# A causal self attention inside a four-level decoder kernel: from one batch at a time to two batches side by side, in two halves

### Which function is being tuned?

```python
h = _rmsnorm(x, attn_norm_w)
qkv = h @ qkv_w + qkv_b                  # 128 -> 1024 + 256 + 256
q = _apply_rope(q, sin, cos)
k = _apply_rope(k, sin, cos)
logits = jnp.einsum('bhqd,bhkd->bhqk', q, k) / math.sqrt(DH)
logits = jnp.where(mask, -jnp.inf, logits)            # j > i
lse = jax.nn.logsumexp(logits, axis=-1, keepdims=True)
denom_log = jnp.logaddexp(lse, attn_sink.reshape(1, H, 1, 1))
attn = jnp.exp(logits - denom_log)
y = jnp.einsum('bhqk,bhkd->bhqd', attn, v)
x = x + (y.reshape(Bx, Tx, H * DH) @ proj_w + proj_b)
```

### What does the change do?

`few_keys_attention` is no longer called here. The work goes in two halves of 16 batches, each with its own projections, attention and output projection. Within a half two batches are taken together, their queries on partitions 0 to 63 and 64 to 127 of a score bank (56 used of each). Instead of Q, the keys are staged with the other head's half zeroed; the causal mask is added in PSUM by a bf16 product of the identity with the mask; the scale moves into the exponential. V is stored as a block diagonal of two copies, so that one value product yields two heads with 128 output rows, already transposed. The zeroed tiles are cleared by GpSimd in the normalisation ahead.

```diff
-def self_attention(nc, g, h0, pack, pack_loaded):
+class AttentionTiles:
+    def __init__(self, ph):
+        QC = QH * DH // P
+        self.Q = ph.sb("Q", [P, QC, B // 2, 64])
+        self.KD = ph.sb("KD", [P, KVH, N // 2])
+        self.VS = ph.sb("VS", [P, B // 2, KVH, 2, DH])
+        self.MK = ph.sb("MK", [P, 2, 2, KVH, 2, S])
+        self.SM = ph.sb("SM", [P, 2, QH, 64])
+    def clear(self, nc, pool, cleared):      # run in the normalisation ahead
+        nc.gpsimd.memset(self.VS[:, :, :, :, :], 0.0).then_inc(cleared, 1)
+        nc.gpsimd.memset(self.MK[:, :, :, :, :, :], 0.0).then_inc(cleared, 1)
+        nc.gpsimd.memset(self.SM[:, :, :, S:64], 0.0).then_inc(cleared, 1)
+        nc.gpsimd.memset(self.Q[:, :, :, S:64], 0.0).then_inc(cleared, 1)
+        pool.wait_ge(cleared, 4)
+
+def self_attention(nc, g, h0, pack, pack_loaded, tiles):
...
+        def project(half):      # rope loop as before, over 2 blocks; then V:
+                        for n in range(B // 4):
...
+                            for t in range(2):
+                                at = (half * B // 2 + 2 * n + t) * S
+                                for h in range(2):
+                                    last = nc.tensor.matmul(vps[n % 2][h * H:h * H + S, t, :], g.HT[:, at:at + S], wv, start=True, stop=True,
+                                                            tile_position=(0, h * H))
...
+                        for n in range(B // 4):     # VectorE
+                            dve.wait_ge(v_full, n + 1)
+                            for h in range(2):
+                                rows = slice(h * H, h * H + S)
+                                nc.vector.tensor_tensor(VS[rows, 2 * n:2 * n + 2, :, h, :], vps[n % 2][rows, :, :].rearrange("p b (k d) -> p b k d", d=DH),
+                                                        bv[rows, :]...to_broadcast([S, 2, KVH, DH]), ALU.add).then_inc(v_out, 1)
+        def attend(half):
+                    def _(pool):
+                        def stage(j):
+                            if j >= 2:
+                                pool.wait_ge(s["scored"], 2 * (j - 1))
+                            for h in range(2):
+                                rows = slice(h * H, (h + 1) * H)
+                                keys = KD[rows, :, 2 * j * S:(2 * j + 2) * S].rearrange("p k (b s) -> p b k s", s=S)
+                                nc.gpsimd.tensor_copy(MK[rows, j % 2, :, :, h, :], keys).then_inc(s["keys_staged"], 1)
+                        def divide(j, f): ...      # SM *= 1/total, heads of half f
+                    def _(pe):
+                        def scores(j, f):
+                            if f == 0:
+                                pe.wait_ge(s["keys_staged"], 2 * (j + 1))
+                            if j >= 1:
+                                pe.wait_ge(s["centred"], 2 * (j - 1) + f + 1)
+                            bank = SC[f]
+                            nc.tensor.matmul(bank[:, 0:FW], identb[:, :], maskb[:, :, :].rearrange("p h s -> p (h s)"), start=True, stop=False, ...)
+                            for c in range(4 * f, 4 * f + 4):
+                                at = (c - 4 * f) * 2 * S
+                                for t in range(2):
+                                    last = nc.tensor.matmul(bank[t * H:(t + 1) * H, at:at + 2 * S], Q[:, c, 2 * j + t, :],
+                                                            MK[:, j % 2, t, c // 2, :, :].rearrange("p x s -> p (x s)"), start=False, stop=True,
+                                                            tile_position=(0, t * H), ...)
+                            last.then_inc(s["scored"], 1)
+                        def turn(j, f):
+                            pe.wait_ge(s["divided"], 2 * j + f + 1)
+                            if j >= 1:
+                                pe.wait_ge(s["copied"], 2 * (j - 1) + f + 1)
+                            for c in range(4):
+                                at = 8 * f + 2 * c
+                                last = nc.tensor.transpose(TP[f][:, c * P:(c + 1) * P], SM[:, j % 2, at:at + 2, :].rearrange("p h k -> p (h k)"), g.ident)
+                            last.then_inc(s["turned"], 1)
+                        def values(j):
+                            for t in range(2):
+                                if j >= 1:
+                                    pe.wait_ge(s["stored"], 2 * (j - 1) + t + 1)
+                                for kv in range(KVH):
+                                    if kv % 2 == 0:
+                                        pe.wait_ge(s["copied"], 2 * j + kv // 2 + 1)
+                                    last = nc.tensor.matmul(OB[t][:, kv * 2 * S:(kv + 1) * 2 * S]..., VS[:, 2 * j + t, kv, :, :].rearrange("p x d -> p (x d)"),
+                                                            PT[:, 2 * kv:2 * kv + 2, t * H:t * H + S], start=True, stop=True)
+                                last.then_inc(s["valued"], 1)
+                        scores(0, 0); scores(0, 1); scores(1, 0); scores(1, 1)
+                        for j in range(PAIRS):
+                            turn(j, 0); turn(j, 1)
+                            if j + 2 < PAIRS:
+                                scores(j + 2, 0); scores(j + 2, 1)
+                            values(j)
+                    def _(act):     # exps: SM and es = exp(scale * x); copy: TP -> PT; store: OB -> Q
+                        exps(0, 0); exps(0, 1)
+                        for j in range(PAIRS):
+                            if j + 1 < PAIRS:
+                                exps(j + 1, 0); exps(j + 1, 1)
+                            copy(j, 0); copy(j, 1)
+                            store(j)
+                    def _(dve):
+                        def centre(j, f):
...
+                            V.tensor_reduce(high, scores, AX.X, ALU.max).then_inc(s["topped"], 1)
...
+                            V.tensor_tensor(high, high, sink[:, heads_of(f)], ALU.max).then_inc(s["sunk"], 1)
...
+                            V.tensor_tensor(SM[:, k, heads_of(f), 0:S], scores, wide(top, k, f), ALU.subtract).then_inc(s["centred"], 1)
+                            V.tensor_tensor(es[:, k, heads_of(f)], sink[:, heads_of(f)], high, ALU.subtract).then_inc(s["sink_sub"], 1)
+                        def invert(j, f): ...     # reduce add of SM, + es, reciprocal
+                        centre(0, 0); centre(0, 1); invert(0, 0); invert(0, 1)
+                        for j in range(PAIRS):
+                            if j + 1 < PAIRS:
+                                if j >= 1:
+                                    dve.wait_ge(s["turned"], 2 * j)
+                                centre(j + 1, 0); centre(j + 1, 1); invert(j + 1, 0); invert(j + 1, 1)
+        def add_out(half): ...      # output projection of 2 blocks of 448, added to h0
+        for half in range(2):
+            project(half)
+            attend(half)
+            add_out(half)
```

More of the change, by code:

```diff
@@ L192, in _, with normalise @@
                 sp.wait_ge(stored, 16 * len(groups))
-def normalise(nc, g, name, src, dst, centre=True, pre=None, again=False, keep=None, gain=None, shift=None):
+def normalise(nc, g, name, src, dst, centre=True, pre=None, again=False, keep=None, gain=None, shift=None, clear=None):
     NT = N // P
@@ L234, in _ @@
                     pre(sp)
+            @block.gpsimd
+            def _(pool):
+                if clear is not None:
+                    clear(pool)
             @block.tensor
@@ L2174, in attention_layout @@
     for name, width in (("w", (QH * DH // P + KVH) * P), ("wv", KVH * DH), ("proj", QH * DH), ("swap", P), ("cos", S), ("sin", S),
-                        ("b", QH * DH // P + KVH), ("bv", KVH * DH), ("sink", QH * DH // P), ("proj_b", 1)):
+                        ("b", QH * DH // P + KVH), ("bv", KVH * DH), ("sink", QH), ("proj_b", 1)):
         out[name] = (at, width)
@@ L2178, in attention_layout @@
     return out, at
-def self_attention(nc, g, h0, pack, pack_loaded):
-    QC, KC = QH * DH // P, KVH
+class AttentionTiles:
[13 more added lines that the diff above has]
+def self_attention(nc, g, h0, pack, pack_loaded, tiles):
+    QC, KC, H = QH * DH // P, KVH, 64
     C = QC + KC
     NQ, NK = QH * DH, KVH * DH
+    FW = QH // 2 * S
+    PAIRS = B // 4
+    HB = NBLK // 2
+    scale = 1.0 / float(np.sqrt(np.float32(DH)))
     layout = attention_layout()[0]
+    Q, KD, VS, MK, SM = tiles.Q, tiles.KD, tiles.VS, tiles.MK, tiles.SM
     def part(name, rows=P):
@@ L2197, in chunks @@
         return t.rearrange("p (c f) -> p c f", f=P)
+    proj, proj_b = chunks(part("proj")), part("proj_b")
+    w, wv, bv, b, cos, sin, swap = chunks(part("w")), part("wv"), part("bv"), part("b"), part("cos"), part("sin"), part("swap")
     with Phase(nc, "sa") as ph:
[L2200 to L2296, removed]
@@ L2298, in self_attention, with members @@
-        with Phase(nc, "saa") as pa:
```

(105 more changed lines are left out.)

93 lines of the change are left out of this document (added).

### What did one profiled run look like?

How to read it: one execution, slowest core, us unless ns; L and a number is a source line. 1 busy time by engine, 2 the same in 40 slices (tenths; PEclk the granted TensorE clock), 3 DMA queues, 4 the chain that set the end, 5 groups by cost and what they waited for, 6 DMA issues and landing times. The chain is left out here.

```text
span 2262.5 us, 29387 instructions
## 1 busy us (share of the span) xinstructions
PE 2098.3 (93%) x10930; PEld 1357.2 (60%) x10930; DVE 1115.0 (49%) x1911; ACT 699.2 (31%) x1413; POOL 773.5 (34%) x765
## 2 busy tenths in 40 slices
PE   5998998998789999888999999799999999998898
PEld 3765555888655555544548995555554666677454
DVE  2442222898347777667777552333333333444223
ACT  2442223787122222244003332122222332221221
POOL 0003200776024444332455441233441344452410
PEclk9997999999689999999996556799999999999899
DMA  7962201000101110000000000233331322211200
GB/s 294 386 253 85 70 31 39 1 0 0 31 34 36 55 60 31 17 1 1 31 0 1 0 0 0 84 126 131 119 120 65 148 83 82 83 56 56 99 33 17
DMA packets 49949, 156.03 MB, mean 69 GB/s; under 512 B 4423, under 2 KB 27060, under 8 KB 49188
## 3 DMA queue, kind: packets, MB, share of 16 engines
q1 hardware_dynamic: 49828, 154.43, 18.7%
HBM read 153.10 MB, written 1.32 MB: 68 GB/s over the span
## 5 line engine op out<-in xcount | busy, mean ns | idle before, releaser
L1950 DVE TENSOR_TENSOR f_h<-f_sg,f_U 128x448 f32<-128x448 f32 x256 | 159.1, 621 | 407.8 <-PE f_U L1904 386.1
L1932 POOL TENSOR_TENSOR f_gx<-f_gx,HT 128x448 f32<-128x448 f32 x160 | 188.8, 1211 | 438.4 <-DMA f_gx<-gates 438.4
L1924 ACT ACTIVATE f_sg<-f_G 128x448 f32<-128x448 f32 x256 | 139.3, 544 | 449.0 <-PE f_G L1899 449.0
L2424 POOL TENSOR_SCALAR x_v<-x_v 125x512 f32<-125x512 f32 x96 | 139.8, 1484 | 144.0 <-DVE x_v L2571 144.0
L2038 ACT ACTIVATE f_sg<-f_zc,f1w_vec 128x448 f32<-128x448 f32 x128 | 85.5, 668 | 202.6 <-DVE f_zc L2048 202.6
L2048 DVE TENSOR_SCALAR f_zc<-f_G,f_low,f_high 128x448 f32<-128x448 f32 x128 | 95.1, 743 | 83.7 <-PE f_G L2012 83.7
L2101 POOL TENSOR_SCALAR f_h<-f_h 128x448 f32<-128x448 f32 x128 | 71.6, 559 | 166.4 <-DVE f_h L2056 166.4
L2571 DVE TENSOR_TENSOR x_v<-x_kv,x_bvb 125x512 f32<-125x512 f32 x96 | 66.4, 692 | 125.5 <-PE x_kv L2461 125.5
L1899 PE MATMUL f_G<-HT,f2h_raw 128*128 128x448 f32 x256 | 118.8, 546 | 4.4 <-PEq L50 4.4
L1904 PE MATMUL f_U<-f_gx,f2h_raw 128*128 128x448 f32 x256 | 118.6, 545 | 4.2 <-POOL f_gx L1932 4.2
L2012 PE MATMUL f_G<-f_xe,f1w_raw 128*128 128x448 f32 x256 | 118.0, 543 | 2.4 <-POOL f_xe L2096 2.4
(11 more groups left out here) (426 smaller groups left out, 4110.1 us busy)
## 6 DMA issues: line engine op xcount, KB each, us to landing
x_ctxT<-in_ctxT_dram SPq DMA_DIRECT2D x32, 1500.0 KB, 11.0
f_gx<-gates SPq DMA_DIRECT2D x48, 896.0 KB, 4.7
x_ctx<-in_ctx_rows_dram SPq DMA_DIRECT2D x16, 1536.0 KB, 10.8
f_gate<-gates SPq DMA_DIRECT2D x8, 896.0 KB, 6.9
f1w_raw<-in_L_ffn_W_dram SPq DMA_DIRECT2D x16, 256.0 KB, 2.9
f2h_raw<-in_L_ffn_W_up_dram SPq DMA_DIRECT2D x64, 64.0 KB, 1.9
f0w_raw<-in_L_ffn_W_dram SPq DMA_DIRECT2D x24, 128.0 KB, 2.2
f3w_WT<-in_f_weights_dram SPq DMA_DIRECT2D x2, 1536.0 KB, 9.0
```

The source lines that it names most:

```text
L1924: nc.scalar.activation(sg[:, n % SB, :], G[n % 2][:, 0:TB], ACT.Silu).then_inc(s["silu_done"], 1)
L1932: nc.gpsimd.tensor_tensor(xe, xe, x[:, block(b)], ALU.mult).then_inc(s["gated_pool"], 1)
L1950: nc.vector.tensor_tensor(h[:, n % HB, :], sg[:, n % SB, :], UP[n % 2][:, 0:TB], ALU.mult).then_inc(s["h_ready"], 1)
L2424: nc.gpsimd.tensor_scalar(vm, vm, 0.0, None, ALU.max).then_inc(s["vals_ready"], 1)
```

### What were the times without the change?

| | |
|---|---|
| median of 3 executions | 2260.1 us (2259.66 to 2268.09) |
| the profiled execution, its own time / its span | 2264.31 us / 2262.5 us |
| mean granted TensorE clock | 0.913 |
| busy share of the span | PE 93%, PEld 60%, DVE 49%, POOL 34%, ACT 31% |
| projections of Q, K and V | from 1093 to 1182 us |
| attention, batch after batch | from 1182 to 1387 us |
| output projection | from 1387 to 1416 us |

### What was predicted before the run?

The clock was to decide the pace: 6.7 us a pair at the higher level, 10 at the lower. Attention minus 81, V evictions plus 7, stage changes plus 5: 2260 - 69 = 2191, with lower-clock starts 2196 us, range 2170 to 2243.

### What happened to the run time?

The kernel now needs 3.7% less time.

The new kernel takes 2176.9 us (2172.26 to 2178.77, 4 runs) against 2259.9 before: a ratio of 0.9628, 95% interval 0.9592 to 0.9663, 83 us less. The profiled execution took 2178.28 us, its span is 2176.5 us, 86.0 less than before. The mean granted clock rose from 0.913 to 0.953.

A forecast was written before the change was run, and what follows sets the result against it.

The forecast's parts named there:

- TensorE at the lower clock set the old pace: Old attention, middle stretch: TensorE busy 152.78 of 155 us at clock 0.54, VectorE only 95.79; 5.9 us a batch.
- the new attention would run at the higher clock: New attention: full clock for most of it, as a neighbouring two-batch attention ran at 1.00; otherwise 10 us a pair.
- TensorE's work at the full clock, about 5 us a pair: New attention loop: scores 3.5, transposes 1.9, values 3.5, masks 0.75, together 9.7 us at the lower clock; half at full.
- The 16 value products: New attention, per pair: 16 value instructions priced like the old scores, 3.5 us at the lower clock.
- The two mask products: New attention, per pair: causal mask added by two products, estimated at 0.75 us at the lower clock.
- VectorE's pace, 6.2 us and 6.7 with slack: New attention loop: two VectorE passes of about 3.1 us per pair, 6.2 us; pace about 6.7 at the higher clock.
- The costs against it: Outside the attention loop: doubled V evictions, plus 7 us, and extra stage boundaries and refills, plus 5 us.
- V's doubled evictions: V stage: values evicted twice, 32 instead of 16 passes of 683 ns, plus 7 us.
- the changes of stage: Between the two halves' stages: three more stage boundaries and refills, plus 5 us.
- Filling and emptying: Ends of each attention half: included in the 62 us forecast for eight pairs, against 205 for the whole old stage.
- the lower clock at the starts: Start of each half: some lower clock, raising the forecast from 2191 to 2196 us.
- The way to the other side: New attention: clock stays low, single score banks leave gaps, 12 us a pair, 2272 us; chance of slower 0.04.

### Why was the prediction right, and 19 us too cautious?

**The main cause.** The attention fell from 205.6 to 111.1 us. The larger part of the 83 us is TensorE's clock: the old loop ran from its 30th microsecond on at a granted clock of 0.50, 6.25 us a batch, while its first three batches had run at 1.00 and 4.5 us. With one unused product per batch added to the old kernel, and nothing else, the clock stayed at 1.00 in the loop and the kernel took 2212.35 us where the kernel before took 2263.0: minus 50. In the traces 46 of these lie in the attention and 2 in the output projection behind it; the rest lies ahead of the changed stages. The new layout runs its loop at 1.00 by itself, and is worth the remaining 35 us (2212.35 against 2176.9; 37 in the stages of the two traces): at the same clock two batches took 9.0 us in the old loop and take 5.55 us in the new one, and the attention 160 us and 111. The projections, which grew, take 10 of that back.

**That TensorE at the lower clock set the old pace: right.** It was busy in all of 1230 to 1290 us at 0.50, VectorE in 33 of 60. What the prediction did not ask is what the old loop would take at the higher clock, 4.5 us a batch; so it could not tell the clock's 48 to 50 us from the layout's 35.

**That the new attention would run at the higher clock: right, but the reason given was not tested.** It was taken from a neighbouring stage of the same layout, which ran at 1.00. The trace shows 1.00 in both loops, 0.50 to 0.70 in the 8 us in which each half fills, and 0.81 and 0.67 where it empties. What made the old loop fall, and above all stay down, is open. It is not narrow score products alone: with 56-column score products in the new kernel the clock in the loops was 1.00 and the time the same, 2175.6 us. It is not TensorE's waits alone: with each row sum taken three times on VectorE the kernel took 2202.7 us; in one half the loop ran at 1.00 with TensorE busy only 79% of it, in the other the clock fell three times and came back each time. The old loop had been busy 85% before it fell, and then TensorE was busy without a gap from 1230 to 1370 us and the clock never came back. The Trainium skill, TensorE: Matmul & The Clock Gate, section A second HAM failure mode: psum-queue depth-cycling, tells of a kernel in which frequent short idles between groups of products were enough to make the clock go up and down. The slowed new loop looks like that; the old loop, which fell once and stayed, does not. What differs beside these is the old transposes of 112 rows, the value products over 56 rows, and score products with 112 weight columns to 56 moving ones; none of these was tried alone.

**TensorE's work at the full clock, about 5 us a pair: right, with two terms off.** With part of VectorE's work left out a pair took 5.16 us, with TensorE never idle. The 16 value products stand in the sum with 3.5 us at the lower clock, where 16 x 196 ns are 3.1; they took 1.87 us at the full clock, so 3.7 at the lower one by doubling, an estimate. The two mask products were put at 0.75 us at the lower clock by an estimate with no row behind it, so 0.37 at the full one; each took 0.29 us there, 0.58 in all.

**VectorE's pace, 6.2 us and 6.7 with slack: this is the step that missed.** The pair takes 5.55 us, and over 16 pairs 1.15 us are 18 us. VectorE's two passes take 2.8 us each, not 3.1. The 3.1 comes out as the sum of the mean durations in the old trace, and these contained waiting: the eight-element maximum with the sink took 655 ns on average in the old loop, where it met GpSimd's staging of Q, an operation of 1.7 us, and 315 ns in the new one, where in one of two cases it meets the end of GpSimd's division. The subtraction behind it took 269 ns and takes 155. Only the addition of the sink's exponential grew, from 167 to 372 ns, as it now meets a division too. With GpSimd idle beside it such an operation takes 155 to 170 ns. And I added half a microsecond of slack for dependences, with no row behind it, where VectorE in fact is busy 95% of the loop.

**The costs against it.** V's doubled evictions plus 7 us and the changes of stage plus 5 were estimated at 12 together. Projections and output together rose by 9.5: V takes 13 us in each half, with TensorE waiting for VectorE, against 17 in all before. Filling and emptying stood in the forecast with 8.4 us in each half of 62 (8 pairs at 6.7 are 53.6), and 5 us more for the lower clock at the starts; a half took 55.6 us, of which 8 pairs at 5.55 are 44.4, so 11.2 us in each half, about the sum of both. So of the 19 us by which the time was put too high (22 between the two traces), 18 are VectorE's pace, and 2 to 3 the costs.

**The way to the other side**, a clock that stays low and gaps in the chain, did not come near: the loop has 0.2 us of TensorE idle time in 5.55.

### What carries over to other kernels?

Read the granted clock inside a loop over time before pricing its products. A loop that is 100% busy at 0.50 may have run faster and with idle time a few iterations earlier, and then an unused product in the gap is a small experiment that shows how much of a rewrite's gain is only the clock; here 48 to 50 of 83 us. Look at the clock of every part of a loop, not of one stretch: in the kernel with each row sum taken three times the loop of one half ran at 1.00, and in the other the clock fell three times. When VectorE's durations are carried to a new schedule, take the shortest of a small operation, not its mean, and look whether GpSimd was running when the long ones began. Once TensorE and VectorE stand within a few per cent of each other (5.2 and 5.55 us a pair here), taking 1.9 us from one buys 0.4.

### What did the runs show of the hardware that was not expected?

In these traces a small VectorE operation with two inputs in SBUF that began well inside a GpSimd operation ended only with it. In the old kernel with its clock held, a maximum over eight elements per row took 1276 ns in the mean of 32, 167 ns being the price of an addition of the same shape while GpSimd stood idle, and in all 30 batches in which it began inside GpSimd's 1.72 us operation it ended 0.02 to 0.03 us after it. That is about 1.1 us in a loop of 4.5. In the new kernel two such operations take 0.59 and 0.50 us, and end with GpSimd's divisions: 0.75 us of 5.55. Reductions, and subtractions with one input in PSUM, ran beside GpSimd at their usual 0.6 us. The Trainium skill states this in SBUF — State Buffer, section Who interferes with whom: a VectorE instruction with two SBUF inputs contends with a GpSimd instruction that reads SBUF, and one that comes second waits for the whole of the other. The traces agree wherever VectorE's operation began 0.2 us or more before the end of GpSimd's; where it began within the last 0.05 us, as the addition did in the kernel with each row sum taken twice, it took its usual time. It was not tried what the new kernel gains when the two small operations are put where GpSimd is idle; with an extra reduction ahead of one of them 0.4 us of wait per pair vanished.

Float32 products of 56 moving columns on two halves of the array side by side take 36 ns an instruction at the full clock (32 in 1.15 us), those of 112 columns 62 ns (16 in 0.99 us). The old score products, 112 weight columns to 56 moving ones over the whole width, took 102 ns at the same clock (30 in 3.06 us in the kernel before), and 196 ns at the lower one (12 in 2.35 us). Splitting a score product by head is nearly free here. Why the old full-width shape took so much more was not taken apart.
